# Attention with a relative position bias: two pairs of key tiles in one visit of the products with v, and six bias tables for nine

**Profiler page.** How to read it: one execution, slowest core, us unless ns; L and a number is a source line. 1 busy time by engine, 2 the same in 40 slices (tenths; PEclk the granted TensorE clock), 3 DMA queues, 4 the chain that set the end, 5 groups by cost and what they waited for, 6 DMA issues and landing times.

```text
span 3992.8 us, 55345 instructions
## 1 busy us (share of the span) xinstructions
PE 3779.2 (95%) x17480; PEld 2177.4 (55%) x17480; DVE 2984.6 (75%) x4107; ACT 2183.2 (55%) x2180; POOL 2234.8 (56%) x1109
## 2 busy tenths in 40 slices
PE   5999699999999999999999999999999999999979
PEld 4888455555555555555555555555555555555557
DVE  6222478887878788888788888888787878788734
ACT  2222266665666556566666566666566666666521
POOL 0000356676766676667666666666666767676420
PEclk9999799999999999999999999999999999999989
DMA  6656623333332324242334243333333332333246
GB/s 224 166 161 163 165 46 83 86 80 91 77 85 69 90 63 107 64 105 58 91 67 104 65 104 66 89 68 89 74 78 91 80 90 68 84 74 93 61 143 248
DMA packets 221552, 390.12 MB, mean 98 GB/s; under 512 B 124640, under 2 KB 126944, under 8 KB 207968
## 3 DMA queue, kind: packets, MB, share of 16 engines
q1 hardware_dynamic: 221280, 386.54, 38.6%
HBM read 147.39 MB, written 88.08 MB: 59 GB/s over the span
## 4 chain that ended last, share of the span: by engine, by line
PE 80%; issue 9%; DVE 9%; DMA 1%; POOL 0%; ACT 0%; DVEq 0%; SPq 0%; POOLq 0%; ACTq 0%
PE ps L596 23%; PE ps L579 15%; PE ps L549 12%; PE ps L583 11%; PE ps L523 10%; DVE junk L1008 4%; PE ps L665 3%; PE ps L604 2%; DVE acc_d L1028 2%; PE ps L611 2%; DVE rows L987 2%; PE ps L558 1%; DMA v_stage<-in_w_qkv 1%; POOL bias L803 0%; DVE maxes L1008 0%
## 5 line engine op out<-in xcount | busy, mean ns | idle before, releaser
L733 ACT ACTIVATE pT<-ps 128x1024 f32<-128x1024 f32 x1152 | 1181.9, 1026 | 1154.8 <-PE ps L583 1149.4
L1008 DVE CUSTOM_DVE_ANT_0 junk<-ps,bias 128x1024 bf16<-128x1024 f32 x1152 | 1377.6, 1221 | 505.5 <-PE ps L549 500.8
L840 POOL TENSOR_TENSOR acc_p<-acc_p,pT 128x1024 f32<-128x1024 f32 x384 | 985.8, 2567 | 672.8 <-ACT pT L733 672.8
L579 PEld LDWEIGHTS ps<-q_rows,k_rows 127*128 127x128 f32 x4608 | 785.0, 190 | 867.9 <-issue 622.1
L596 PE MATMUL ps<-pT,v_sb 128*64 128x512 f32 x4608 | 1245.5, 619 | 0.6 <-DVE o_sum L1046 0.4
L579 PE MATMUL ps<-q_rows,k_rows 127*128 127x256 f32 x4608 | 1036.1, 306 | 34.6 <-issue 34.4
L583 PE MATMUL ps<-q_hi,k_st 128*128 128x512 f32 x2304 | 911.6, 396 | 0.0
L549 PE MATMUL ps<-k_mov,q_hi 128*128 128x512 f32 x2304 | 677.3, 399 | 52.0 <-DVE maxes L1008 39.8
L719 ACT ACTIVATE k_rows<-rows 64x1024 fp32r<-64x1024 f32 x576 | 608.1, 1056 | 30.5 <-DVE rows L987 16.4
L1028 DVE TENSOR_TENSOR acc_d<-acc_d,pT 128x1024 f32<-128x1024 f32 x384 | 589.5, 1535 | 39.4 <-ACT pT L733 34.3
L803 POOL TENSOR_TENSOR bias<-row_t,col_t 128x1920 bf16<-128x1920 f32 x144 | 539.4, 3747 | 4.7 <-DMA col_t<-in_col_win 4.3
(11 more groups left out here) (74 smaller groups left out, 2751.1 us busy)
## 6 DMA issues: line engine op xcount, KB each, us to landing
k_rows<-k_mov SPq DMA_DIRECT2D x192, 768.0 KB, 9.2
q_scratch<-qk_stage SPq DMA_DIRECT2D x96, 256.0 KB, 3.8
k_scratch<-qk_stage SPq DMA_DIRECT2D x96, 256.0 KB, 3.2
q_hi<-q_scratch SPq DMA_DIRECT2D x192, 128.0 KB, 8.3
k_mov<-k_scratch SPq DMA_DIRECT2D x48, 512.0 KB, 3.9
k_st<-k_scratch SPq DMA_DIRECT2D x48, 512.0 KB, 4.2
x_sb<-in_xT SPq DMA_DIRECT2D x8, 1536.0 KB, 11.3
v_scratch<-v_stage SPq DMA_DIRECT2D x48, 256.0 KB, 2.6
```

Source lines behind the costliest of these rows:

```text
L579: nc.tensor.matmul(bank[:, qb * n:(qb + 1) * n], k_rows[0:KB, g % 2, qb, j * 128:(j + 1) * 128], q_rows[0:KB, g % 2, qb * n:(qb + 1) * n], ...
L733: nc.scalar.activation(pT[:, s % PT], ps_slot[slot], ACT.Exp).then_inc(exp_done, 1)
L840: nc.gpsimd.tensor_tensor(acc_p[:], src, pT[:, s % PT], ALU.add).then_inc(pool_added, 1)
L1008: nc.vector.tensor_tensor_reduce(out=junk[:, c, :], in0=ps_slot[slot].rearrange("p a n -> p (a n)"), in1=bias[:, cb, c, row:row + KU], sca ...
```

**Old kernel.**

| what | before |
|---|---|
| median of three runs | 3994.82 us |
| lowest and highest | 3993.27, 3995.57 us |
| the profiled execution: span | 3992.8 us |
| TensorE matmuls busy | 3779.2 us (95%) |
| VectorE busy | 2984.6 us (75%) |
| ScalarE busy | 2183.2 us (55%) |
| GpSimd busy | 2234.8 us (56%) |
| L596 matmuls (products with v) | x4608, 1245.5 us busy, idle before 0.6 us |
| L733 ScalarE, exponent of a pair | x1152, mean 1026 ns |
| L1028 VectorE, add of a pair | x384, mean 1535 ns |
| L803 GpSimd, a bias table | x144, 539.4 us busy, mean 3747 ns |
| L558 of two successive groups | start at 2202.44 us and at 2236.89 us |
| chain that ended last, by engine | PE 80%, issue 9%, DVE 9%, DMA 1% |

**Computes.**

```python
x_flat = _gn(x).reshape(b, s, d)                      # b=2, s=3072, d=512
q, k, v = split(x_flat @ w_qkv)                       # 8 heads of 64
attn = einsum('bhqd,bhkd->bhqk', q, k) * 64 ** -0.5
attn = attn + (rel_row_tab[rel_row] + rel_col_tab[rel_col])   # transposed to heads first
out = einsum('bhqk,bhkd->bhqd', softmax(attn), v)
return x + (out @ w_out)
```

**Modification.** The products with v are no longer made at each step for the pair before, but at each even step for the two pairs before, one directly behind the other; at step 0 these are the last two pairs of the group before. The exponent buffers go from four to six. The bias tables, which depend only on the difference of the column blocks except for one that is kept twice, are six for each head; their column inputs are five in place of nine, and the steps at which GpSimd builds them are other ones. VectorE's waits for the tables follow. The order of S and M, and all else, stays.

```diff
-PT = 4
+PT = 6
 BUILDS = {
-    (0, 1): ("E", 2, 0, 0), (0, 6): ("R", 0, 0), (0, 8): ("E", 2, 1, 0),
-    (1, 1): ("E", 2, 2, 0),
-    (2, 1): ("E", 0, 0, 1), (2, 6): ("R", 4, 1), (2, 8): ("E", 0, 1, 1),
-    (3, 1): ("E", 0, 2, 1), (3, 6): ("R", 3, 1), (3, 8): ("E", 1, 0, 1),
-    (4, 1): ("E", 1, 1, 1), (4, 6): ("R", 2, 1),
-    (5, 1): ("E", 1, 2, 1), (5, 6): ("R", 1, 1),
+    (0, 1): ("E", 3, 0), (0, 6): ("R", 0, 0), (0, 8): ("E", 4, 0),
+    (1, 1): ("E", 5, 0),
+    (2, 1): ("E", 0, 1), (2, 6): ("R", 4, 1),
+    (3, 1): ("E", 1, 1), (3, 6): ("R", 3, 1),
+    (4, 1): ("E", 2, 1), (4, 6): ("R", 2, 1),
+    (5, 6): ("R", 1, 1),
 }
+BUILT_BEFORE = {0: 3, 2: 4, 4: 6}
+def bias_of(cb, kb):
+    return ND if cb == kb == NCB - 1 else cb - kb + NCB - 1
...
-            bias = sb("bias", [128, NCB, NCB, UR * CB], BF16, two)
+            bias = sb("bias", [128, ND + 1, UR * CB], BF16, two)
-            col_t = sb("col_t", [128, NCB, NCB, CB], F32, two)
+            col_t = sb("col_t", [128, ND, CB], F32, two)
...
-                        if s > 0:
+                        if s > 0 and s % 2 == 0:
+                            products(it, g, s - 2)
                             products(it, g, s - 1)
-                        elif not (first and g == 0):
+                        elif s == 0 and not (first and g == 0):
+                            products(*before(it, g), NP - 2)
                             products(*before(it, g), NP - 1)
...
-                    dve.wait_ge(bias_ready, NCB * (NCB * it + cb + 1))
+                    dve.wait_ge(bias_ready, (ND + 1) * it + BUILT_BEFORE[g])
...
-                    in1=bias[:, cb, c, row:row + KU], scale=1.0, scalar=LOWEST,
+                    in1=bias[:, bias_of(cb, c), row:row + KU], scale=1.0, scalar=LOWEST,
```

More of the change, by code:

```diff
@@ L82 @@
 TABLE_STEPS = [3, 4, 5, 6, 7, 8]
+FIRST_BIAS = (2, 1, 0)
 BUILDS = {
[6 rows of a table removed]
[6 rows of a table added]
 }
+BUILT_BEFORE = {0: 3, 2: 4, 4: 6}
 ROW_BUILDS = [(g, what[1], what[2]) for (g, s), what in BUILDS.items() if what[0] == "R"]
@@ L422, in head @@
                         load_row_tables(it + 1)
-                        sp.wait_ge(bias_ready, NCB * NCB * (it + 1))
+                        sp.wait_ge(bias_ready, (ND + 1) * (it + 1))
                         load_bias_tables(it + 1)
@@ L649, in _ @@
             over_heads(pe, head)
+            products(NIT - 1, NG - 1, NP - 2)
             products(NIT - 1, NG - 1, NP - 1)
@@ L798, in _, with build_bias @@
             pool.reg_mov(group_reg, 0)
-            def build_bias(it, cb, kb):
+            def build_bias(it, n):
                 pool.wait_ge(bias_in, 32 * (it + 1))
                 nc.gpsimd.tensor_tensor(
-                    bias[:, cb, kb, :].rearrange("p (u j) -> p u j", j=CB),
+                    bias[:, n, :].rearrange("p (u j) -> p u j", j=CB),
                     row_t[:].unsqueeze(2).to_broadcast([128, UR, CB]),
-                    col_t[:, cb, kb, :].unsqueeze(1).to_broadcast([128, UR, CB]), ALU.add
+                    col_t[:, n if n < ND else NCB - 1, :].unsqueeze(1).to_broadcast([128, UR, CB]), ALU.add
                 ).then_inc(bias_ready, 1)
@@ L850, in diagonals @@
                 op.then_inc(diag_ready, 1)
-            for kb in range(NCB):
-                build_bias(0, 0, kb)
+            for n in FIRST_BIAS:
+                build_bias(0, n)
             subtract_columns(0)
@@ L858, in _ @@
                 sum_rows(n, d)
-            for kb in range(NCB):
-                build_bias(0, 1, kb)
             def head(it, first, last):
@@ L877, in head @@
                             wait(pool, unit_maxed, NU * (G + 1))
-                            build_bias(it + what[-1], what[1], what[2])
+                            build_bias(it + what[-1], what[1])
                         else:
@@ L1131 @@
     row_at = (p // CB)[:, None] - np.arange(UR)[None, :] + (IMG_H - TR) + IMG_H - 1
-    blocks = np.arange(NCB) * CB
     col = np.arange(CB)
-    col_at = ((p % CB)[:, None, None, None] + blocks[None, :, None, None] - blocks[None, None, :, None]
-              - col[None, None, None, :] + IMG_W - 1)
+    col_at = ((p % CB)[:, None, None] + (np.arange(ND) - (NCB - 1))[None, :, None] * CB
+              - col[None, None, :] + IMG_W - 1)
     r_at = np.arange(QB)[:, None] - np.arange(WR)[None, :] + (IMG_H - QB) + IMG_H - 1
@@ L1164 @@
         "row_win": np.tile(row_tab.T[:, row_at], (B, 1, 1)),
-        "col_win": np.tile(col_tab.T[:, col_at], (B, 1, 1, 1, 1)),
+        "col_win": np.tile(col_tab.T[:, col_at], (B, 1, 1, 1)),
         "row_rows": np.tile(row_rows, (B, 1, 1)), "col_rows": np.tile(col_rows, (B, 1, 1, 1)),
```

**Outcome.** The edit saved 4.0% of the run time.

| what | before | after |
|---|---|---|
| median | 3994.12 us (4 runs) | 3834.39 us (4 runs) |
| lowest and highest | 3993.27, 3995.57 us | 3833.3, 3837.51 us |
| ratio, 95% interval | | 0.960 (0.9586 to 0.9614) |
| span of the profiled execution | 3992.8 us | 3831.5 us |
| start of the first and of the last products with v | 505.7, 3829.1 us | 502.4, 3667.8 us |

The account below looks back on a forecast made before the run. TensorE was taken to bound the groups. From 3995 us, 145 us of switches came off, 45 us of waits were added and 10 us for fewer tables came off: about 3885 us, 3820 to 3970 us in 8 of 10 cases.

Parts of the forecast that it names:

- Its bottleneck (TensorE): TensorE bounds the groups: its matmuls are busy 95% of the span, and products with v wait 0.6 us in all.
- fewer switches into and out of the products: On TensorE, six switches in and out per group vanish: 0.22 to 0.3 us per merger, 127 to 170 us for 576.
- the waits: TensorE fills of slots refilled in runs, with no products between, wait for exponent or VectorE: about 40 us taken back.
- the fewer table builds: 48 fewer bias tables free 180 us of GpSimd, not on the path; may shorten VectorE's adds, counted as 10 us.
- the price of the added pair: On TensorE, two products more in the same visit add at most 2 x 0.48 = 0.96 us.
- 0.3 us twice in a group for the exponent: A fill behind an S and two M waits for a 1.03 us exponent, estimated 0.3 us twice in a group.
- The way to the other side: VectorE still at merge and adds; M5 waits 2 us per group, exponents 0.6 us: 4100 us; chance of slower 0.12.
- maximum fill M5: Last fill in the run S3 M3 M4 S4 M5 on TensorE; claimed to wait whenever VectorE lags.

**Why the prediction was right, and which of its terms were not.**

The prediction was 3885 us with 3820 to 3970 us; 3834.39 us was measured, faster, as forecast, and 50 us below the likeliest case. Its bottleneck (TensorE) and its main mechanism (fewer switches into and out of the products) were right. Three sizes were off: the switches saved 51 us more than it had in its sum, the waits gave back 53 us more, and the fewer table builds saved 53 us more. That the first two cancel is luck; the 50 us that are left are those of the builds.

**The main cause: fewer switches of tile shape on TensorE, which is on the path.** The merger brought 98 us of the 160 us: with it alone undone the kernel took 3932.23 us. It took 68 us off the kernel before when it was made alone (3927.87 us). The prediction put the saving at 0.22 to 0.3 us for each merger, 145 us in the sum; by the distances in the two traces it is 0.34 us, 196 us in 576 mergers. What failed in this term was the price of the added pair: 0.96 us, from the 0.48 us between the first and the second half of a visit. That first distance is longer than the following ones, which run at 0.43 us, and the added pair costs 0.86 us. With products 128 columns wide, at the same type and with the same semaphores, the switch was gone (1.96 us from the products' start to the first matmul of q with k behind them, 1.95 us of it streaming), which shows that the shape is what is paid for. The Trainium skill, TensorEngine Tiling (Array Packing), Key Properties, has that "Changing tiling mode (not just tile) drains the TensorE"; the traces here agree in that the cost comes with the change of shape and is gone without it, and they give the price, 0.34 us for a visit in and out.

**What the merger gives back was sized too small.** TensorE refills three PSUM slots in turn, with the scores of a pair (a score fill, drained by the exponent) or with scores for the maximum of the following group (a maximum fill, drained by VectorE). The prediction had about 40 us, 45 us in its sum, for waits of refilled slots, of it 0.3 us twice in a group for the exponent. 196 us saved and 98 us gained leave 98 us given back; merging the wide products, where nothing is saved, made that kernel 87 us slower (4593.92 against 4507.03 us, one run each). The distances from each fill's start to the next start, with the merger against without it and summed over the groups, show where. 37 us lie at the score fill of pair 2, behind two maximum fills: it waits for the exponent as foreseen, 0.3 us, but once in a group and not twice, and what follows it comes 0.1 us later still. 29 us lie at the second of the two maximum fills of step 6, which starts 0.2 us late in each group: its slot is that of the maximum fill three before it, which VectorE still drains. In the profile such waits show at the loads of weights for the maximum fills (us in total, times, longest; without the merger, then with it):

```profile
PEld ps L556 <- DVE maxes L1013: 32.4, 24, 7.3
PEld ps L556 <- DVE maxes L1016: 81.4, 134, 7.3
```

16 us lie at the first score fill of a group, 11 us ahead of L565 (`max_rows`), which waits for the last maxima of a group, and the rest in places of under 4 us each; together 101 us, against 198 us of switches by the same count. In the wide kernels the same fills are late, and `max_rows` is not: 44 us at the score fill of pair 2, 29 us at step 6 and 13 us at a group's first score fill are 86 of their 87 us. With three pairs in a visit the same loss is plain: TensorE's waits for the exponent went from 18 to 150 us, for the maxima from 21 to 174 us, and the kernel took 4188.62 us.

**The second cause was taken for a side effect.** The prediction counted 10 us for the 48 fewer table builds, since GpSimd "isn't on the path". With the merger undone 63 us were left, and three builds for each head put back into a tile that nobody reads took the kernel from 3932.23 to 3988.44 us, with the groups as long as before the change (3323.8 against 3323.4 us). VectorE's add of a pair takes 1.22 us when GpSimd is idle and 3.1 to 3.9 us when it begins beside a table build; with a third of the builds gone this happened to 16 adds in place of 46, and their mean fell from 1535 to 1369 ns, that of the row work (L987) from 2074 to 1675 ns. VectorE stands ahead of TensorE at the last maxima of a group: TensorE's waits for them fell from 91.5 to 37.4 us. So an engine of 56% load set the time through another's slowness. The Trainium skill, GPSIMD Engine Reference, Key points, says that it "Shares its SBUF interfaces with VectorE" and names instructions with two SBUF inputs; the trace agrees, since the adds and the row work (two SBUF inputs) are slowed and the maxima (one input in PSUM) keep their 1.22 us in all kernels.

**The buffers.** Six exponent buffers brought nothing that was seen. With six buffers but the builds put back the groups were as long as before. With the merger and four buffers ScalarE wasn't held up: all but one of 1152 exponents began within 0.15 us of the end of their scores or of ScalarE's work before them. The merger with six tables and four buffers was not run.

**The way to the other side**, that TensorE waits 2 us in each group at the maximum fill M5 because VectorE is at its merge and adds, didn't come about: by the distances that fill waits under 0.05 us with two pairs in a visit. With three pairs it waits some 0.8 us, still not 2 us; most of that kernel's loss lies at other fills.

**The sum as it came out**: 196 us saved by switches, 98 us given back, 63 us from the builds, 161 us in all. The two parts are not independent. Made alone they save 68 and 63 us; the remaining 30 us come only when both are there. The merger moves the adds of VectorE to an earlier point of the builds beside them: an add beside a build takes 4.3 us in place of 3.1 us. So the third fewer builds take 97 us off the adds in the merged kernel (680.9 to 584.0 us busy) and 64 us without the merger (589.5 to 525.6 us). By the distances of TensorE, the 28 us that the groups gain from both together are 22 us ahead of `max_rows` and 21 us at the first score and maximum fills of a group, less some 15 us elsewhere.

**What to carry to other kernels.**

Matmuls of another tile shape cost a fixed 0.34 us for each visit here, so group them by shape, not by type; but each grouping makes the fills of the other kind denser, and with three PSUM slots two pairs were the best of the three visit lengths tried, while three pairs lost 9% against two. Price the added piece by its distance deep in a stream, not by the first distance behind a switch. An engine with much idle time isn't free if its operations slow those of an engine that feeds the path: look at the mean against the undisturbed duration of the same operation, and at what stands behind it.

**What the runs showed of the hardware.**

- A change between 64 and 128 stationary columns costs 0.08 to 0.10 us going in, and together with the way out 0.34 us. The weights of the other shape were not loaded ahead (the load starts with its matmul, at 2213.80 us), while 128-column float32r weights load under the 128-column float32 matmuls before them (at 2106.55 us).
- A semaphore wait between two products of one shape whose exponent is ready costs nothing: the halves follow at 0.43 us.
- An add on VectorE that begins while GpSimd adds a table from two SBUF inputs ends about 1.1 us after GpSimd does (1014.84 against 1013.76 us), almost its whole undisturbed 1.22 us: 46 times in the kernel before, always 1.08 us.
